# FFN down products with tokens on partitions, in a fused attention and expert block

## The diff under test

The down products are turned round: the activations (128 hidden channels x 128 tokens) are the stationary operand and 256 columns of down weights are streamed, so the accumulator holds tokens on partitions, four tiles of 256 channels. It is evicted to `ytok` in that layout, which takes the place of `yT`. The transposes `yT` and `yT2`, their places in the plan, and their use of `tail` are gone. The statistics wait for the eviction and read `ytok` in SBUF, the normalization reads it too, and the addition waits for the normalization. In the planner, a chain of an FFN result holds the token region from its normalization (`lf`) to its addition. The next eviction waits for the normalization of the block before.

```
-    TAKE = ("x1T", "yT", "x2T", "mix", "x3T", "route", "routeT", "wT", "yT2", "lf")
+    TAKE = ("x1T", "x2T", "mix", "x3T", "route", "routeT", "wT", "lf")
...
-        return [([("evac", b)], 1), ([("yT", b)], 1), ([("ls", ("f", b))], STATS),
+        return [([("evac", b)], 1), ([("ls", ("f", b))], STATS),
                 ([("lf", ("f", b))], 1), ([("add", ("f", b))], 1)]
...
-            what = items[0][1][0] if kind == "lf" else ""
-            if kind in ("yT", "yT2", "mix") or what in ("m", "e"):
+            if kind in ("mix", "lf"):
                 holder = ch
...
-        yT = sb(r3, "yT", [P, KC, B], F32)
+        ytok = sb(r3, "ytok", [P, TB, D], F32)
+        acc_tok = acc[:, :, :].rearrange("p h (t d) -> p (h t) d", d=D)
...
-                    src = tok if what == "d" else tail_tok
+                    src = tok if what == "d" else ytok
...
-                        prev = ("yT", ab - 1) if ab - 1 < NB else ("yT2", ab - 1 - NB)
-                        act.wait_ge(S["back_full"], back_no[prev] + 1)
-                    cp(yT[:], acc[:]).then_inc(S["acc_evac"], 1)
+                        prev = ("f", ab - 1) if ab - 1 < NB else ("z", ab - 1 - NB)
+                        act.wait_ge(S["normed"], normed_no[("lf", prev)] + 1)
+                    cp(ytok[:], acc_tok).then_inc(S["acc_evac"], 1)
...
-                for c in range(KC):
-                    if first_ffn:
-                        whi, wlo = (w[:, u, P * c:P * (c + 1)] for w in w2)
-                    else:
-                        e, f = divmod(u, FC)
-                        whi, wlo = (w[:, e % 4, f, P * c:P * (c + 1)] for w in wd[e // 4])
-                    mm(acc[:, c, :], whi, hi[:], start=(u == 0), stop=False)
-                    mm(acc[:, c, :], whi, lo[:], start=False, stop=False)
-                    m = mm(acc[:, c, :], wlo, hi[:], start=False, stop=last)
+                if first_ffn:
+                    whi, wlo = (w[:, u, :] for w in w2)
+                else:
+                    e, f = divmod(u, FC)
+                    whi, wlo = (w[:, e % 4, f, :] for w in wd[e // 4])
+                for t in range(TB):
+                    xhi, xlo = (x[:, P * t:P * (t + 1)] for x in (hi, lo))
+                    mm(acc_tok[:, t, :], xhi, whi, start=(u == 0 and t % 2 == 0), stop=False)
+                    mm(acc_tok[:, t, :], xhi, wlo, start=False, stop=False)
+                    m = mm(acc_tok[:, t, :], xlo, whi, start=False, stop=last and t % 2 == 1)
                 m.then_inc(S["down_done"], 1)
...
-                elif kind in ("yT", "yT2"):
-                    pe.wait_ge(S["acc_evac"], it[1] + 1 + (NB if kind == "yT2" else 0))
-                    for t in range(TB):
-                        for c in range(KC):
-                            m = nc.tensor.transpose(tail_tok[:, t, P * c:P * (c + 1)], yT[:, c, P * t:P * (t + 1)],
-                                                    ident_f[:])
-                    m.then_inc(S["back_full"], 1)
```

More of the change, by code:

```diff
@@ L246, in after_experts @@
     def after_experts(b):
-        return [([("evac2", b)], 1), ([("yT2", b)], 1), ([("ls", ("z", b))], STATS),
+        return [([("evac2", b)], 1), ([("ls", ("z", b))], STATS),
                 ([("lf", ("z", b))], 1), ([("add", ("z", b)), ("store", b)], 1)]
@@ L336, in sandwich_kernel @@
     xhi_no = index_of(plan2, ("x2T", "x3T"))
-    back_no = index_of(plan2, ("x1T", "yT", "x2T", "mix", "x3T", "route", "routeT", "wT", "yT2"))
+    back_no = index_of(plan2, ("x1T", "x2T", "mix", "x3T", "route", "routeT", "wT"))
+    normed_no = {it: i for i, it in enumerate(x for x in plan2 if x[0] == "lf" and x[1][0] in ("f", "d", "z"))}
     with ExitStack() as ctx:
@@ L1227, in scalar_stage2 @@
                                                    scale=rsf[:, k % 3, t:t + 1], bias=nbf[:, k % 3, t:t + 1])
-                    ins.then_inc(S["normed" if what == "d" else "back_drained"], 1)
+                    ins.then_inc(S["normed"], 1)
                 elif kind in ("evac", "evac2"):
@@ L1273, in source @@
                 if what in ("f", "z"):
-                    return tail_tok
+                    return ytok[:]
                 if what == "d":
@@ L1295, in vector_stage2 @@
                     if what in ("f", "z"):
-                        dve.wait_ge(S["back_full"], back_no[("yT" if what == "f" else "yT2", b)] + 1)
+                        dve.wait_ge(S["acc_evac"], b + 1 + (0 if what == "f" else NB))
                     elif what == "d":
@@ L1321, in vector_stage2 @@
                     base = x1 if what == "f" else x23
-                    if what == "d":
-                        dve.wait_ge(S["normed"], b + 1)
-                    else:
-                        dve.wait_ge(S["back_drained"], back_no[("yT" if what == "f" else "yT2", b)] + 1)
+                    dve.wait_ge(S["normed"], normed_no[("lf", it[1])] + 1)
                     vv.tensor_tensor(xblk(x23, b), xblk(base, b), tok[:], ALU.add).then_inc(S["added"], 1)
@@ L1427, in tensor_stage2 @@
                     pe.wait_ge(S["misc_drained"], n_misc)
-                elif kind in ("x1T", "yT", "x2T", "mix", "x3T", "route", "routeT", "wT", "yT2") and back_no[it]:
+                elif kind in ("x1T", "x2T", "mix", "x3T", "route", "routeT", "wT") and back_no[it]:
                     pe.wait_ge(S["back_drained"], back_no[it])
```

## The computation

```
# first FFN (1024 hidden)
hidden = silu(x @ W1.T) * (x @ W3.T)
hidden = fwht(hidden)                    # folded into W2 ahead of time
out    = hidden @ W2.T
# experts (8 x 256 hidden)
h      = silu(einsum('btd,edf->betf', x, Wg)) * einsum('btd,edf->betf', x, Wu)
out    = einsum('bte,betd->btd', weights, einsum('betf,efd->betd', h, Wd))
```

## Where the time went without the edit

| what | value |
|---|---|
| median of three executions (lowest to highest) | 929.94 us (927.1 to 929.98) |
| the profiled execution's own time, and its span | 926.36 us, 924.5 us |
| TensorE matmuls busy | 754.1 us, 82% of the span, 5252 matmuls |
| TensorE weight loads busy | 473.9 us (51%) |
| VectorE, ScalarE, GpSimd busy | 625.2, 516.7, 399.2 us |
| mean granted TensorE clock, as a share of full speed | 0.947 |
| chain that ended last, by engine | TensorE 45%, VectorE 33%, ScalarE 12%, issue 6% |

### Its profile

One profiled execution on the slowest core, in us unless ns is written; L12 is line 12 of the kernel. 1 busy time (PEld: TensorE's weight loads), 2 busy tenths in 40 slices (PEclk: granted clock), 3 DMA queues, 4 the chain that ended last, 5 costly groups with the idle time before them and its releaser, 6 DMA issues.

```text
span 924.5 us, 13795 instructions
## 1 busy us (share of the span) xinstructions
PE 754.1 (82%) x5252; PEld 473.9 (51%) x5252; DVE 625.2 (68%) x1150; ACT 516.7 (56%) x727; POOL 399.2 (43%) x445
## 2 busy tenths in 40 slices
PE   1577777677877677877788998899989999999994
PEld 0333333232322222222236876688778778778883
DVE  7788797989979989898606556667764574452211
ACT  1356587657877667777893644445534433443322
POOL 4103577108810313000003665467567666756763
PEclk9889799989979989899999998999999999999998
DMA  3001100100010000100000010031111011011000
GB/s 102 23 2 24 46 1 10 61 1 1 24 24 25 1 1 1 46 1 1 1 1 1 24 46 23 0 138 46 46 47 46 23 46 46 23 47 46 23 0 23
DMA packets 20785, 25.30 MB, mean 27 GB/s; under 512 B 3280, under 2 KB 19152, under 8 KB 19696
## 3 DMA queue, kind: packets, MB, share of 16 engines
q1 hardware_dynamic: 20720, 24.43, 8.4%
HBM read 20.17 MB, written 2.16 MB: 24 GB/s over the span
## 4 chain that ended last, share of the span: by engine, by line
PE 45%; DVE 33%; ACT 12%; issue 6%; POOL 3%; DMA 0%; ACTq 0%; POOLq 0%; DVEq 0%
DVE pmax L751 20%; ACT pexp L830 7%; PE pair L1453 5%; PE pair L1455 5%; PE pair L1454 5%; PE pair L1416 3%; PE pair L1418 3%; PE pair L1417 3%; PE pair L956 3%; PE pair L938 3%; PE pair L1447 2%; PE pair L1448 2%; PE tail L976 2%; PE tail L1486 1%; DVE dtmp L701 1%
## 5 line engine op out<-in xcount | busy, mean ns | idle before, releaser
L751 DVE TENSOR_REDUCE pmax<-pair 128x2 f32<-128x1024 f32 (+3 forms) x320 | 325.8, 1060 | 49.8 <-PE pair L938 31.6
L830 ACT ACTIVATE pexp<-pair 128x1024 bf16<-128x1024 f32 (+3 forms) x320 | 278.4, 897 | 94.3 <-PE pair L962 56.7
L1290 DVE TENSOR_TENSOR act<-act,pair 128x512 f32<-128x512 f32 x96 | 65.8, 686 | 186.4 <-ACT act L1203 186.2
L1134 POOL TENSOR_TENSOR hid<-act,hid 128x512 fp32r<-128x512 f32 x96 | 125.4, 1307 | 133.1 <-ACT hid L1175 133.1
L956 PE MATMUL pair<-qmt,kz 64*128 64x512 bf16 (+3 forms) x640 | 122.8, 381 | 48.9 <-DVE pmax L751 43.0
L938 PE MATMUL pair<-kz,qt 64*128 64x512 bf16 (+3 forms) x640 | 122.8, 381 | 46.8 <-ACT pexp L830 24.7
L1175 ACT ACTIVATE hid<-act 128x512 fp32r<-128x512 f32 x96 | 60.5, 630 | 142.9 <-POOL act L1163 120.5
L1163 POOL TENSOR_TENSOR act<-act,wb 128x512 f32<-128x512 f32 x64 | 88.4, 1381 | 46.7 <-DVE act L1290 46.7
L649 POOL TENSOR_TENSOR sdb<-veb,half 128x4 bf16<-128x4 bf16 x12 | 12.3, 1024 | 222.4 <-DVE veb L693 222.4
L1203 ACT ACTIVATE act<-pair 128x512 f32<-128x512 f32 x96 | 57.0, 593 | 69.6 <-PE pair L1455 39.8
L956 PEld LDWEIGHTS pair<-qmt,kz 64*128 64x128 bf16 x640 | 31.5, 95 | 124.9 <-DVE pmax L751 81.5
(11 more groups left out here) (203 smaller groups left out, 1408.0 us busy)
## 6 DMA issues: line engine op xcount, KB each, us to landing
wb<-router_rows SPq DMA_DIRECT2D x8, 1024.0 KB, 4.7
stage<-in_wg SPq DMA_DIRECT2D x8, 256.0 KB, 2.7
stage<-in_wu SPq DMA_DIRECT2D x8, 256.0 KB, 2.9
stage<-in_wd SPq DMA_DIRECT2D x8, 256.0 KB, 5.0
out_x<-x SPq DMA_DIRECT2D x4, 512.0 KB, 2.9
kz<-kstack SPq DMA_DIRECT2D x12, 128.0 KB, 2.4
x<-in_x SPq DMA_DIRECT2D x4, 256.0 KB, 3.4
stage<-in_w1t SPq DMA_DIRECT2D x2, 512.0 KB, 3.9
```

The costliest lines, as they stand in the source:

```text
L751: nc.vector.tensor_reduce(pmax[s % 2][:, R * t + pr:R * t + pr + 3:2, c], pair[score_no[it] % 3][:, :, 0:w], AX.X, ALU.max).then_inc(S["ma ...
L830: nc.scalar.activation(pexp[n % PEXP][:, :, c0:B], pair[score_no[it] % 3][:, :, c0:B], ACT.Exp, scale=DH ** -0.5).then_inc(S["exp_done"], 1)
L1134: g.tensor_tensor(hid[n % 3][1][:], act_s[n % 3][:], hid[n % 3][0][:].bitcast(F32), ALU.subtract).then_inc(S["lo_done"], 1)
```

## On the chip

The kernel needs nearly the same time, 0.44% more.

The changed kernel takes 933.45 us (median of 20 executions, 927.92 to 937.11) against 929.26 us before (20 executions, 924.54 to 932.26). The ratio is 1.0044, with a 95% interval of 1.0025 to 1.0063: slower by about 4.1 us. The profiled execution has a span of 930.1 us against 924.5.

What follows compares the result with a forecast made beforehand. TensorE was taken to set the pace: 6.7 us of added products against 7.3 us of removed transposes, a tie 0.6 us to the good, with perhaps another microsecond from side chains. Forecast 929.0 us, range 925.3 to 932.8.

Steps and rivals of the forecast that it cites:

- no change as the likeliest outcome: Whole kernel: a time within 0.3% of the kernel before, chance 0.54, against 0.27 for faster and 0.19 for slower.
- The products cost 6.7 us: TensorE's down products: a unit goes from 1.365 to 1.435 us, over 96 units 6.7 us more.
- The transposes give back 7.3 us: TensorE: seven sets removed inside the stream save 6.2 us, the last one in the tail about 1.1 us.
- The strongest way to slower: Down products on TensorE: at 0.125 us each between 512-column products they add 6.2 us more, ending near 935 us.
- 1.5 us of waiting for the eviction: TensorE's waits before the transposes, outside the tail: 1.5 us may vanish or pass to the next block's first down product.
- side chains can go a little earlier: Side work: results in SBUF hold the shared PSUM region for less long, worth perhaps another microsecond.

## Looking back

### Why the prediction was wrong

The prediction was 929.0 us in a range of 925.3 to 932.8, with no change as the likeliest outcome; measured were 933.45 us, slower by 0.44%. **The main cause is the new order of the side work (the layernorms, mixing and routing that a planner interleaves with the units of FFN work), not the turned products**: with the planner's order of before and everything else of the change kept, the kernel took 928.4 us, ratio 1.0000 to the kernel before, while with the new order it is at 1.0044 (intervals 0.9978 to 1.0021 and 1.0025 to 1.0063). So the order alone costs about 0.44%, 4.1 us; in one trace of each it is 6.0 us between the first unit of FFN work and the last. (A unit is 128 hidden channels of one block; 0 to 31 are the first FFN, 32 to 95 the experts.)

- *The products cost 6.7 us, 0.070 us a unit, read from the mixing products of the same form.* Right in sum, partly by luck. With the old order and no transposes, the new products took 928.4 us and the old ones 922.3 us: 1.0000 against 0.9929 of the kernel before, 6.6 us (6.1 by the medians). The twelve products took the 1.43 us forecast, but a unit grew by 0.10 and not 0.070, since the 512-column products behind them start a little farther apart too; 96 units would make 9.6 us, and waits swallowed part of it, most of all in the first FFN: with the old products cut in two, which costs the same 0.10 a unit, units 0 to 33 grew by 1.0 us and not 3.3. For the gap between single products the Trainium skill, in "TensorE: Matmul & The Clock Gate", section "Back-to-back issue gap", gives columns/2.4 + 2.5 ns at full clock; an estimate from that page is 216 ns for 512 columns and 109 for 256, so 15 ns a unit. This trace has 227 and 119 in a stream, and the measured numbers decide.
- *The transposes give back 7.3 us.* Right: with them alone left out of the kernel before (its results then stay in the wrong layout) it took 922.3 us, ratio 0.9929, 6.6 us less. In the tail the statistics start 1.2 us sooner after the eviction.
- *The strongest way to slower: twelve products between others don't keep their pace.* Wrong: they did, at 0.119 us each. The kernel ended near that way's 935 us for another reason.
- *1.5 us of waiting for the eviction may vanish or pass on.* It passed on: the down products waited 3.3 us for evictions (1.3 us with the old order).
- *The step that failed: side chains can go a little earlier, worth perhaps another microsecond.* The diff was read as work that leaves a list. But the list is made by a planner from half-unit slots and a rule of who holds a region, and both changed. "Earlier" moved the router's chain of the second block onto the splits of the experts' weights (into high and low parts, on ScalarE and VectorE), and the mixing products ahead of the products that release the weights' load. The term was forecast as a gain of about 1 us and is a loss of 4.1 us; the sum without it was a tie, as measured. The sum also took every product at full clock: between the first unit and the last the new order has TensorE idle for 2.85 us more and, because its granted clock stands at 0.50 for 17.1 us and not 10.2, busy for 3.14 us more with the same products.

The loss sits where the shifted steps meet the splits: 4.0 us in units 33 to 47, 2.0 us in units 0 to 33, and none in units 47 to 95, where the same steps shift with no weights to split. The 2.0 us are not longer waits (14.31 us idle against 14.12) but one more stretch at half clock; the 4.0 are 2.65 us of idle time and 1.37 us of slower products. In the traces of both orders each stretch at half clock begins within 1.1 us of the end of a wait of TensorE, which suggests that a moved wait costs more than its length; no run held the clock fixed to price this by itself. With only the half-unit slot given back, units 0 to 33 lost nothing (0.93 us better than the order of before) but the kernel took 937.4 us; with only the old hold of the region given back it took 933.04 us. The Trainium skill says in "TensorE: Matmul & The Clock Gate", section "Architectural detail: the array is 16× 32×32, not 1× 128×128", that ScalarE and VectorE take their queues strictly first in, first out. The trace agrees: a multiply whose input was ready at 662.58 us started at 666.52, behind 3.9 us of other VectorE work.

In units 33 to 47 the loss lies in two places: 2.3 us in unit 34, where the down weights came late and an addition stands right behind a normalization, and 2.6 us in units 41 to 43, behind the crowded gap of VectorE, 1.6 of them in the one unit at half clock; the other units give back 0.9. That these places are the cause is argued from the traces: no run moved one of these steps alone. Whether a planner that also counts the splits would keep the change's gains was not run either.

### What to carry to other kernels

When a diff touches a planner or any list that several engines follow in order, write out the list before and after and read which steps now stand between two units, above all beside large work that the planner doesn't count. A trade on TensorE that sums to zero (here 6.6 us of products for 6.6 us of transposes) leaves the outcome to the order. To price such a change, put the order back as a whole; giving back one rule at a time made another bad order. Compare not only the waits of two traces but also the busy time of the same products and the granted clock: here half of the trace's loss stood there.

### What the runs showed of the hardware that had not been expected

- Cutting a 512-column fp32r product in two costs the same with either operand stationary: 4.18 us an expert unit in both, against 4.08, at a granted clock of 1.00 in these stretches. That is about 0.012 us for each further product, and some 0.03 us more in the six 512-column products that follow twelve short ones.
- The length of a weight load's record is not the pace of the products: at 256 columns each record lasts 0.19 us, but the products, each with a load of its own, start 0.119 us apart, so the loads overlap one another.
- Stretches at half clock stand at the end of waits of TensorE. In the changed kernel, between units 0 and 95, the granted clock is 0.50 in five stretches, 17.1 us in all, which begin within 0.8 us of the end of waits of 2.3, 3.0, 2.1, 1.3 and 2.7 us; behind the last, 512-column products start 0.42 us apart and not 0.23, and the unit takes 1.56 us more. Not every wait has one: none follows the wait of 2.0 us that ends at 632.90 us.
